# An attention GRU: transposed inputs from the host, scoring by group, and a recurrence in another order

## The chip, the core and the metric

One core of a Trainium2 chip (trn2). The metric is the device time of one execution in microseconds, from the program's first instruction to its last; the median of three runs stands for a kernel. Host work ahead of the launch is not in it.

## What is computed

```python
B, T, IN, H = 1024, 200, 128, 128                      # all float32
aw  = einsum('bti,hi->bth', targets, W_w) + W_b
att = softmax(sum(aw * history_states, -1), axis=1)     # over the 200 steps
xu, xr, xg = (history_states @ w.T + b for each of xu, xr, xg)
def step(h, t):
    u = sigmoid(xu[t] + h @ hu_w.T + hu_b) * att[t]
    r = sigmoid(xr[t] + h @ hr_w.T + hr_b)
    g = tanh(xg[t] + r * (h @ hg_w.T + hg_b))
    return (1 - u) * h + u * g
out = concat([h_last, targets[:, 0]]) @ ln2_w.T + ln2_b
```

## The kernel before

The batch of 1024 is cut in two halves (groups g) of 512 rows, so that a 512-column float32 tile fills one PSUM bank. A unit is one step of one group; 400 units make a pass over the inputs, and there are two passes.

**Scoring** (`unit_a` L269, ScalarE L411, VectorE L486). For each unit TensorE transposes the history's four 128x128 blocks (L264) into a bank, ScalarE copies that out as `histT` (L414), TensorE multiplies by `w_att` (four float32 matmuls of 129 columns, L281, which the trace counts as eight passes), and VectorE forms the four dot products with the targets (L496). The transposes of unit n+1 go ahead of the matmuls of unit n. VectorE's products of unit n must be over before TensorE's matmuls of unit n+2 start (`a_dots`), as there are two pairs of banks. Loop body: 16 units (8 steps); its last act is a copy of 8 steps of scores (L502). SP refills quarter buffers of 4 steps of one group, 1 MB each, one for history and one for targets (L193 to L199). A run in DRAM is 4 steps of 128 floats, 2 kB.

**The turn.** Maximum (L506), exponentials (L426), scaling (L524) and transposes (L309, L315) for both groups; the weights of the attention go to DRAM (L214, L216) and come back broadcast over the partitions as `att_bc` (L209), 1 MB for two steps, 8 kB per partition. TensorE also transposes the gates' weights (L302), `ln2_w` and the first targets. 

**Recurrence** (`unit`). Float32 products are made from split operands: w = w_hi + w_lo, x = x_hi + x_lo, three matmuls per product (lo*hi, hi*hi, hi*lo), so 6 products are 18 matmuls of 512 columns per unit. The groups alternate: unit n works on group n % 2. The order in a unit of TensorE (L327 to L354) is: the state's high part for u, r and hg (6), its low part for the three (L338, 3), the four history transposes of unit n+2 (L349), the history for u, candidate and r of unit n+1 (9, L323 to L325). ScalarE (L442): u, r, rounding of the other group's state `h_hi`, rounding of the history `x_hi`, tanh. VectorE (L537): reset product `rg` from the bank `hg_ps` (L541), `pre` = rg + the history's candidate bank (L544), `x_lo` (L534), `keep` (L550), u*g (L553), the new state (L555). GpSimd (L242): `ua` = u * att_bc (L247) and the state's low part `h_lo` (L251). The state lies in SBUF. SP loads history and att_bc per 4 steps (L220 to L227). Then the last linear layer (L387 to L404) in blocks of 128 columns, and two stores.

The order is written out by hand; waits on counting semaphores hold it.

## Time and profile before

| | |
|---|---|
| median of 3 runs | 2458.5 us (2457.82 to 2458.6) |
| the profiled execution, its span | 2458.4 us |
| TensorE busy | 2419.5 us, 98% |
| VectorE busy | 2060.5 us, 84% |
| ScalarE busy | 1434.9 us, 58% |
| GpSimd busy | 1020.6 us, 42% |
| DMA moved | 422.11 MB, mean 172 GB/s |

A share of busy time is a mean over stages. What limits a stage is read from the stretch alone, from its order of time and from its waits. A matmul's printed duration runs to its modelled end, so successive ones overlap; the pace is in the starts.

### The profile page before, as it was taken

The numbers are of one execution on the slowest core, as the hardware profiler recorded it, in microseconds if no ns is written. First come the engines' busy times: TensorE is split into PE (matmuls) and PEld (weight loads), VectorE is DVE, ScalarE is ACT, GpSimd is POOL, SyncE is SP. The second block draws the span as 40 slices with busy tenths as digits, with TensorE's granted clock in tenths as the row PEclk, the third lists the DMA queues.
The fourth block names the chain that finished last, engine by engine and source line by source line (L and its number), as shares of the span: only waits on it lengthen the run. The fifth ranks groups of instructions, "written<-read, shape, count | busy, mean of one in ns | idle before, by whom it ended". The sixth has DMA issues, their size and how long they took to land.

```text
span 2458.4 us, 42705 instructions
## 1 busy us (share of the span) xinstructions
PE 2419.5 (98%) x13680; PEld 2063.0 (84%) x13680; DVE 2060.5 (84%) x5651; ACT 1434.9 (58%) x2425; POOL 1020.6 (42%) x805
## 2 busy tenths in 40 slices
PE   8999999988999999999999999999999999999999
PEld 8999999987888888888888888888888888888887
DVE  6888888877888888888888888888888888888887
ACT  3444444435666666666666666666666666666665
POOL 0000000002555555555555555555555555555554
PEclk9999999999999999999999999999999999999999
DMA  9999999994322322322322323323323223223220
GB/s 357 387 387 387 387 387 387 387 368 149 137 102 102 136 102 102 136 102 102 136 95 110 136 83 122 125 83 133 115 90 136 104 101 136 102 102 136 102 103 9
DMA packets 177301, 422.11 MB, mean 172 GB/s; under 512 B 7614, under 2 KB 10687, under 8 KB 164487
## 3 DMA queue, kind: packets, MB, share of 16 engines
q1 hardware_dynamic: 177286, 421.92, 46.6%
q8 instruction: 9, 0.15, 0.0%
q14 instruction: 6, 0.04, 0.0%
HBM read 420.55 MB, written 1.34 MB: 172 GB/s over the span
## 4 chain that ended last, share of the span: by engine, by line
PE 95%; DVE 2%; issue 1%; DMA 1%; DVEq 0%; ACT 0%; SPq 0%
PE bank L281 13%; PE bank L264 13%; PE bank L325 11%; PE bank L334 11%; PE bank L338 11%; PE bank L323 11%; PE bank L335 11%; PE bank L324 11%; DVE prod_junk L496 2%; DMA hist_buf<-in_r_history_states 0%; DMA w_att<-in_L_rec_W_b 0%; DVE s_dots L496 0%; PE bank L402 0%; DVEq L486 0%; PE bank L397 0%
## 5 line engine op out<-in xcount | busy, mean ns | idle before, releaser
L247 POOL TENSOR_TENSOR ua<-u,att_bc 128x512 f32<-128x512 f32 x400 | 518.8, 1297 | 1427.5 <-ACT u L445 838.8
L496 DVE CUSTOM_DVE_ANT_0 prod_junk<-bank,targ_buf 128x128 f32<-128x128 f32 x1600 | 472.1, 353 | 82.8 <-PE bank L281 25.7
L445 ACT ACTIVATE u<-bank,bias 128x512 f32<-128x512 f32 x400 | 275.3, 688 | 434.5 <-PE bank L338 434.5
L541 DVE SCALAR_TENSOR_TENSOR rg<-bank,bias,r 128x512 f32<-128x512 f32 x400 | 300.2, 751 | 269.1 <-ACT r L447 263.3
L251 POOL TENSOR_TENSOR h_lo<-h,h_hi 128x512 fp32r<-128x512 f32 x399 | 519.7, 1303 | 0.0
L323 PE MATMUL bank<-x_hi,w_lo 128*128 128x512 f32 x1200 | 507.9, 423 | 0.0
L264 PE MATMUL bank<-ident,hist_buf 128*128 128x128 f32 x3200 | 481.7, 273 | 11.3 <-DMA hist_buf<-in_r_history_states 8.9
L334 PE MATMUL bank<-h_hi,w_hi 128*128 128x512 f32 x1200 | 476.9, 397 | 1.4 <-DVE rg L541 1.4
L325 PE MATMUL bank<-x_lo,w_hi 128*128 128x512 f32 x1200 | 478.0, 398 | 0.0
L335 PE MATMUL bank<-h_hi,w_lo 128*128 128x512 f32 x1200 | 474.4, 395 | 0.0
L324 PE MATMUL bank<-x_hi,w_hi 128*128 128x512 f32 x1200 | 473.2, 394 | 0.0
L264 PEld LDWEIGHTS bank<-ident,hist_buf 128*128 128x128 f32 x3200 | 389.0, 141 | 67.3 <-issue 9.6
L281 PE MATMUL bank<-w_att,histT 128*128 128x129 f32 x3200 | 428.4, 277 | 13.7 <-DVE s_dots L496 8.3
L414 ACT ACTIVATE histT<-bank 128x512 f32<-128x512 f32 x400 | 238.8, 597 | 327.0 <-PE bank L264 327.0
L454 ACT ACTIVATE bank<-pre,bias 128x512 f32<-128x512 f32 x400 | 277.0, 692 | 245.4 <-DVE pre L544 245.4
L281 PEld LDWEIGHTS bank<-w_att,histT 128*128 128x128 f32 x3200 | 392.4, 193 | 18.7 <-issue 18.5
L338 PE MATMUL bank<-h_lo,w_hi 128*128 128x512 f32 x1200 | 346.5, 397 | 0.0
L544 DVE TENSOR_TENSOR pre<-rg,bank 128x512 f32<-128x512 f32 x400 | 274.9, 687 | 13.8
L555 DVE TENSOR_TENSOR h<-ug,bank 128x512 f32<-128x512 f32 x400 | 274.7, 687 | 13.9
L550 DVE SCALAR_TENSOR_TENSOR bank<-ua,h 128x512 f32<-128x512 f32 x400 | 276.7, 692 | 0.0
L534 DVE TENSOR_TENSOR x_lo<-bank,x_hi 128x512 fp32r<-128x512 f32 x400 | 273.4, 683 | 3.2 <-ACT x_hi L440 3.2
L334 PEld LDWEIGHTS bank<-h_hi,w_hi 128*128 128x128 f32 x1200 | 226.9, 189 | 56.0 <-issue 1.8
(56 smaller groups left out, 2355.3 us busy)
## 6 DMA issues: line engine op xcount, KB each, us to landing
hist_buf<-in_r_history_states SPq DMA_DIRECT2D x200, 1024.0 KB, 7.3
targ_buf<-in_r_targets SPq DMA_DIRECT2D x100, 1024.0 KB, 12.3
att_bc<-att_dram SPq DMA_DIRECT2D x100, 1024.0 KB, 6.1
targ<-in_r_targets SPq DMA_DIRECT2D x1, 512.0 KB, 4.7
att_dram<-attT_lo SPq DMA_DIRECT2D x1, 512.0 KB
out_dram<-out_sb SPq DMA_DIRECT2D x2, 256.0 KB, 2.3
att_dram<-attT_hi SPq DMA_DIRECT2D x1, 288.0 KB
ln_nat<-in_L_rec_ln_w SPq DMA_DIRECT2D x1, 128.0 KB
```

The source lines that it names most:

```text
L247: nc.gpsimd.tensor_tensor(ua_sb[g][:, :], u_sb[g][:, :], att_bc[c][:, tt, g * N:(g + 1) * N], ALU.mult).then_inc(ua_done, 1)
L251: nc.gpsimd.tensor_tensor(h_lo[1 - g][:, :], h_all[1 - g][:, :], h_hi[1 - g][:, :].bitcast(F32), ALU.subtract).then_inc(hlo_done, 1)
L264: last = nc.tensor.transpose(dst[:, k * P:(k + 1) * P], hist_buf[c][:, g * HB + k, tt, :], ident[:, :])
L281: last = nc.tensor.matmul(vA[j % 2][k // 2][:, k % 2 * VC:k % 2 * VC + H + 1], histT[j % 2][:, k * P:(k + 1) * P], w_att[:, :], start=True ...
L323: nc.tensor.matmul(dst[:, :], w_lo[:, w, :], x_hi[g][:, :], start=True, stop=False)
L324: nc.tensor.matmul(dst[:, :], w_hi[:, w, :], x_hi[g][:, :], start=False, stop=False)
L325: nc.tensor.matmul(dst[:, :], w_hi[:, w, :], x_lo[g][:, :], start=False, stop=w == XG)
L334: nc.tensor.matmul(dst[:, :], w_hi[:, w, :], h_hi[g][:, :], start=w == HG, stop=False)
L335: nc.tensor.matmul(dst[:, :], w_lo[:, w, :], h_hi[g][:, :], start=False, stop=False)
L338: nc.tensor.matmul(dst[:, :], w_hi[:, w, :], h_lo[g][:, :], start=False, stop=True)\
L496: last = nc.vector.tensor_tensor_reduce(out=prod_junk[:, j % 2, k, :], in0=v[:, 0:H], in1=targ_buf[c][:, g * HB + k, tt, :], scale=1.0, sc ...
L541: nc.vector.scalar_tensor_tensor(out=rg_sb[g][:, :], in0=hg_ps[:, :], scalar=bias[:, 5:6], in1=r_sb[g][:, :], op0=ALU.add, op1=ALU.mult).t ...
```

## The change

The host hands over the history as [group, chunk of 5 steps, feature, step, 512 rows], so already transposed, and the targets as [group, chunk, partition, block, step, feature]; both give 10 kB runs per partition. The weights come transposed in one array with the biases. Chunks are 5 steps of one group (1.3 MB), four buffers for each of the two inputs.

Scoring takes group 0's 200 units, then group 1's. The matmuls read the loaded history directly. Group 0's maximum, exponentials and scaling follow its last unit; its transposes stand behind the first 20 units of group 1. Loop body: 20 units of one group. Group 1's softmax follows its last unit, and the first slots of the recurrence are issued on TensorE ahead of its transposes.

In the recurrence a slot (one unit) has the same 18 matmuls and no transposes. The reset gate's three come first, on one bank for both groups; the history for the candidate comes last in its own slot, after `reset_state` has written the reset product into that bank, and adds to it. The state lies in PSUM. tanh, u*g and the reset product work in the candidate's bank. `h_lo` is made by VectorE (`low_state`), `x_lo` by GpSimd (`split_low`), `keep` goes to SBUF, the add `pre` is gone. TensorE's two helpers wait for `u_done` and `r_done` of the slot at hand ahead of the history's matmuls for the next. The loops of the recurrence have 20 slots. SP waits, per chunk of one group, for `xl_done` and then for `ua_done`. The last layer is one matmul of 512 columns per operand and group, with its bias added at the eviction, and the output is stored transposed.

The core of the diff (removed lines are those of the listing above):

```diff
+        r_ps = bank("r_ps")
+        u_ps = [bank(f"u_ps{g}") for g in range(G)]
+        hg_ps = bank("hg_ps")
+        xg_ps = [bank(f"xg_ps{g}") for g in range(G)]
+        h_ps = [bank(f"h_ps{g}") for g in range(G)]
+        v_ps = [[h_ps[0], h_ps[1]], [hg_ps, u_ps[1]]]
+        attT_lo_ps = [r_ps, hg_ps]
+        attT_hi_ps = [u_ps[0], h_ps[1]]
...
+        hist_buf = [sb(f"hist_buf{i}", [P, TC, N]) for i in range(BUFS)]
+        targ_buf = [sb(f"targ_buf{i}", [P, KB, TC, P]) for i in range(BUFS)]
+        att_bc = [[sb(f"att_bc{g}{i}", [P, TC, N]) for i in range(2)] for g in range(G)]
...
+            with nc.Fori(1, B_ITERS, engines=(ENGINE.SP,), hint_back_edge=True) as i:
                 for c in range(2):
+                    for g in range(G):
+                        used = i * SLOTS - (SLOTS - (c + 1) * G * TC - g + 1)
+                        sp.wait_ge(xl_done, used)
+                        load_hist_at(2 * g + c, g, i * 2 + c)
+                        sp.wait_ge(ua_done, used)
+                        load_att(g, c, i * (2 * TC) + c * TC)
...
+            def split_low(n, s):
+                pool.wait_ge(xh_done, n + 1)
+                nc.gpsimd.tensor_tensor(x_lo[s % XB][:, :], x_of(s), x_hi[s % XB][:, :].bitcast(F32), ALU.subtract)\
+                    .then_inc(xl_done, 1)
+            def weigh(i, n, s):
+                t, g = s // G, s % G
+                c = t // TC % 2
+                if t % TC == 0:
+                    pool.wait_ge(att_in[g][c], (i + 1) * DMA)
                 pool.wait_ge(u_done, n + 1)
+                nc.gpsimd.tensor_tensor(ua_sb[g][:, :], u_sb[g][:, :], att_bc[g][c][:, t % TC, :], ALU.mult)\
+                    .then_inc(ua_done, 1)
+            def slot(i, j, ahead):
+                n = i * SLOTS + j
+                if ahead:
+                    split_low(n + 2, j + 2)
+                weigh(i, n, j)
...
+            def unit_a(first, i, j):
+                b = j // TC
+                n = i * BODY + (first + j)
+                if j % TC == 0:
+                    pe.wait_ge(hist_in[b], (i + (first // BODY + 1)) * DMA)
                 pe.wait_ge(a_dots, n + 1)
+                for k in range(KB):
+                    last = nc.tensor.matmul(v_ps[j % 2][k // 2][:, k % 2 * VC:k % 2 * VC + P + 1],
+                                            hist_buf[b][:, j % TC, k * P:(k + 1) * P], w_att[:, :],
                                             start=True, stop=True)
                 last.then_inc(a_v, 1)
...
+            def from_history(dst, w, s, start, stop):
+                x = s % XB
+                nc.tensor.matmul(dst[:, :], lo(w), x_hi[x][:, :], start=start, stop=False, skip_group_check=True)
+                nc.tensor.matmul(dst[:, :], hi(w), x_hi[x][:, :], start=False, stop=False, skip_group_check=True)
+                return nc.tensor.matmul(dst[:, :], hi(w), x_lo[x][:, :], start=False, stop=stop,
+                                        skip_group_check=True)
+            def state_hi(dst, w, g, start):
+                nc.tensor.matmul(dst[:, :], hi(w), h_hi[g][:, :], start=start, stop=False, skip_group_check=True)
+                nc.tensor.matmul(dst[:, :], lo(w), h_hi[g][:, :], start=False, stop=False, skip_group_check=True)
+            def state_lo(dst, w, g):
+                return nc.tensor.matmul(dst[:, :], hi(w), h_lo[g][:, :], start=False, stop=True,
+                                        skip_group_check=True)
+            def gates_of_state(n, g):
+                pe.wait_ge(hh_done, n - 1)
+                state_hi(r_ps, HR, g, False)
+                pe.wait_ge(hl_done, n - 1)
+                state_lo(r_ps, HR, g).then_inc(r_mm, 1)
+                state_hi(u_ps[g], HU, g, False)
+                pe.wait_ge(rg_done, n)
+                state_hi(hg_ps, HG, g, True)
+                state_lo(hg_ps, HG, g).then_inc(g_mm, 1)
+                state_lo(u_ps[g], HU, g).then_inc(u_mm, 1)
+            def gates_of_history(n, s, opening):
+                g = s % G
+                pe.wait_ge(xl_done, n + 1)
+                if opening:
+                    from_history(u_ps[g], XU, s, True, True).then_inc(u_mm, 1)
+                    if s > 0:
+                        pe.wait_ge(r_done, s)
+                    from_history(r_ps, XR, s, True, True).then_inc(r_mm, 1)
+                else:
+                    pe.wait_ge(u_done, n - 1)
+                    from_history(u_ps[g], XU, s, True, False)
+                    pe.wait_ge(r_done, n)
+                    from_history(r_ps, XR, s, True, False)
+            def slot(i, j, ahead):
+                n = i * SLOTS + j
+                gates_of_state(n, j % G)
+                if ahead:
+                    gates_of_history(n + 1, j + 1, False)
                 pe.wait_ge(rg_done, n + 1)
+                from_history(xg_ps[j % G], XG, j, False, True).then_inc(xg_mm, 1)
...
+            pe.wait_ge(w_lo_ready, 1)
+            pe.wait_ge(attT_lo_out, 1)
+            pe.wait_ge(attT_hi_out, 1)
+            gates_of_history(0, 0, True)
+            pe.wait_ge(a_dots, UNITS + 2)
+            gates_of_history(1, 1, True)
+            pe.wait_ge(rg_done, 1)
+            from_history(xg_ps[0], XG, 0, False, True).then_inc(xg_mm, 1)
+            att_transpose(1)
+            gates_of_history(2, 2, False)
+            pe.wait_ge(rg_done, 2)
+            from_history(xg_ps[1], XG, 1, False, True).then_inc(xg_mm, 1)
             pe.wait_ge(attT_lo_out, 2)
             pe.wait_ge(attT_hi_out, 2)
...
+            def split_high(i, n, s, first):
+                b = 2 * (s % G) + s // G // TC % 2
+                if s // G % TC == 0:
+                    act.wait_ge(hist_in[b], (i + (2 * A_ITERS + 1 + s // SLOTS)) * DMA)
+                if not first:
+                    act.wait_ge(xg_mm, n - 3)
+                nc.scalar.activation(x_hi[s % XB][:, :], x_of(s), ACT.Copy).then_inc(xh_done, 1)
...
+            def slot(i, j, ahead):
+                n, g = i * SLOTS + j, j % G
+                candidate(n - 1, 1 - g)
+                reset_gate(n, g)
+                if ahead:
+                    split_high(i, n + 2, j + 2, False)
+                update_gate(n, g)
+                round_state(n - 1, 1 - g)
...
+            def keep_part(n, g):
+                dve.wait_ge(ua_done, n + 1)
+                dve.wait_ge(h_done, n - 1)
+                nc.vector.scalar_tensor_tensor(out=keep_sb[g][:, :], in0=ua_sb[g][:, :], scalar=-1.0,
+                                               in1=h_ps[g][:, :], op0=ALU.add, op1=ALU.mult)
+            def new_part(n, g):
+                dve.wait_ge(g_done, n + 1)
+                nc.vector.tensor_tensor(xg_ps[g][:, :], ua_sb[g][:, :], xg_ps[g][:, :], ALU.mult).then_inc(ug_done, 1)
+            def state(n, g, dst):
+                dve.wait_ge(ug_done, n - 1)
+                nc.vector.tensor_tensor(dst[:, :], xg_ps[g][:, :], keep_sb[g][:, :], ALU.subtract)\
+                    .then_inc(h_done, 1)
+            def reset_state(n, g):
                 dve.wait_ge(r_done, n + 1)
+                dve.wait_ge(g_mm, n - 1)
+                nc.vector.scalar_tensor_tensor(out=xg_ps[g][:, :], in0=hg_ps[:, :], scalar=bias(B_HG),
                                                in1=r_sb[g][:, :], op0=ALU.add, op1=ALU.mult).then_inc(rg_done, 1)
+            def low_state(n, g):
+                dve.wait_ge(hh_done, n + 1)
+                nc.vector.tensor_tensor(h_lo[g][:, :], h_ps[g][:, :], h_hi[g][:, :].bitcast(F32), ALU.subtract)\
+                    .then_inc(hl_done, 1)
...
+            def slot(i, j):
+                n, g = i * SLOTS + j, j % G
+                keep_part(n - 1, 1 - g)
+                new_part(n - 1, 1 - g)
+                state(n - 1, 1 - g, h_ps[1 - g])
+                reset_state(n, g)
+                low_state(n - 1, 1 - g)
...
+        "in_hist": hist.reshape(GROUPS, N, T // TC, TC, P).transpose(0, 2, 4, 3, 1),
+        "in_targ": targ.reshape(GROUPS, N // P, P, T // TC, TC, P).transpose(0, 3, 2, 1, 4, 5),
```

## Rows read from the trace of the kernel before

**Rows 1.** The page, the chain that ended last: shares of the span by engine.

```profile
PE 95%; DVE 2%; issue 1%; DMA 1%; DVEq 0%; ACT 0%; SPq 0%
```

**Rows 2.** Busy time by stretch; then granted clock, DMA share, GB/s.

```profile
50.00:540.00 490.00, 481.74 (x4300) 477.15 (x4299) 429.60 (x2889) 213.74 (x358) 0.00 (x0) 1.00 1.05 387
560.00:580.00 20.00, 12.52 (x98) 11.53 (x97) 15.71 (x82) 9.99 (x26) 0.00 (x0) 0.85 0.37 124
1000.00:2000.00 1000.00, 1000.00 (x4729) 812.80 (x4729) 842.88 (x1291) 637.52 (x1075) 548.90 (x430) 1.00 0.30 113
...
1520.00:1524.00 4.00, 4.00 (x20) 3.23 (x20) 3.27 (x6) 2.38 (x5) 1.97 (x2) 1.00 1.02 426
```

**Rows 3.** Order of time, recurrence, TensorE and its first reader: start, us, engine, line.

```profile
1502.15 0.87 PE L338 MATMUL bank<-h_lo,w_hi 128*128 128x512 f32 x3
1502.58 0.69 ACT L445 ACTIVATE u<-bank,bias 128x512 f32<-128x512 f32 x1 [1.09 <-PE bank L338]
...
1502.85 0.60 PE L264 MATMUL bank<-ident,hist_buf 128*128 128x128 f32 x4
```

**Rows 4.** Order of time, the same unit, ScalarE, GpSimd and VectorE.

```profile
1503.17 0.68 ACT L447 ACTIVATE r<-bank,bias 128x512 f32<-128x512 f32 x1
...
1503.42 1.29 POOL L247 TENSOR_TENSOR ua<-u,att_bc 128x512 f32<-128x512 f32 x1 [2.17 <-ACT u L445]
...
1503.74 0.63 ACT L450 ACTIVATE h_hi<-h 128x512 fp32r<-128x512 f32 x1
...
1503.95 0.75 DVE L541 SCALAR_TENSOR_TENSOR rg<-bank,bias,r 128x512 f32<-128x512 f32 x1 [0.66 <-ACT r L447]
...
1504.68 1.29 POOL L251 TENSOR_TENSOR h_lo<-h,h_hi 128x512 fp32r<-128x512 f32 x1
...
1505.94 0.69 DVE L550 SCALAR_TENSOR_TENSOR bank<-ua,h 128x512 f32<-128x512 f32 x1
...
1506.54 0.68 DVE L553 TENSOR_TENSOR ug<-ua,bank 128x512 f32<-128x512 f32 x1
...
1507.26 0.69 DVE L555 TENSOR_TENSOR h<-ug,bank 128x512 f32<-128x512 f32 x1
```

**Rows 5.** Order of time, 592 to 594 us: TensorE behind a wait for VectorE.

```profile
592.37 0.75 DVE L541 SCALAR_TENSOR_TENSOR rg<-bank,bias,r 128x512 f32<-128x512 f32 x1 [5.83 <-issue]
...
593.27 0.47 PE L334 MATMUL bank<-h_hi,w_hi 128*128 128x512 f32 x1 [1.38 <-DVE rg L541]
```

**Rows 6.** Order of time, scoring at 300 us and its last units on VectorE.

```profile
300.27 1.06 PE L281 MATMUL bank<-w_att,histT 128*128 128x129 f32 x8
...
301.37 0.20 DVE L502 COPY scores<-s_dots 128x64 f32 x1
...
302.12 0.36 DVE L496 CUSTOM_DVE_ANT_0 prod_junk<-bank,targ_buf 128x128 f32<-128x128 f32 x1 [0.56 <-DVE scores L502]
...
568.66 0.35 DVE L496 CUSTOM_DVE_ANT_0 prod_junk<-bank,targ_buf 128x128 f32<-128x128 f32 x1
...
568.94 0.35 DVE L496 CUSTOM_DVE_ANT_0 prod_junk<-bank,targ_buf 128x128 f32<-128x128 f32 x1
...
569.28 0.36 DVE L496 CUSTOM_DVE_ANT_0 prod_junk<-bank,targ_buf 128x128 f32<-128x128 f32 x1
```

**Rows 7.** Order of time, TensorE's first instruction and its longest stop in scoring.

```profile
6.79 1.09 PE L264 MATMUL bank<-ident,hist_buf 128*128 128x128 f32 x4 [6.79 <-DMA hist_buf<-in_r_history_states]
...
547.13 1.44 PE L281 MATMUL bank<-w_att,histT 128*128 128x129 f32 x5 [5.43 <-issue]
```

**Rows 8.** Order of time, the turn: maximum, load of the weights, first weighting.

```profile
570.85 1.82 DVE L506 TENSOR_REDUCE neg_max<-scores 128x8 f32<-128x1600 f32 x1
...
585.25 1.97 SPq L209 DMA_DIRECT2D att_bc<-att_dram  x4
...
590.15 1.29 POOL L247 TENSOR_TENSOR ua<-u,att_bc 128x512 f32<-128x512 f32 x1 [588.68 <-DMA att_bc<-att_dram]
```

**Rows 9.** Order of time, the last eviction ahead of the last store.

```profile
2454.95 0.69 DVE L567 COPY out_sb<-bank 128x512 f32<-128x512 f32 x1 [3.18 <-PE bank L402]
```

More of the change, by code:

```diff
@@ new lines, in _ @@
+            with nc.Fori(0, A_ITERS, engines=(ENGINE.PE,), hint_back_edge=True) as i:
+                for j in range(BODY):
+                    unit_a(0, i, j)
+            pe.wait_ge(w_hi_ready, 1)
+            for g in range(G):
+                nc.tensor.matmul(xg_ps[g][:, :], hi(XU), w_hi[:, 0:N], start=True, stop=True, skip_group_check=True)
+            for j in range(BODY):
+                unit_a(T, 0, j)
+            att_transpose(0)
+            with nc.Fori(1, A_ITERS, engines=(ENGINE.PE,), hint_back_edge=True) as i:
+                for j in range(BODY):
+                    unit_a(T, i, j)
@@ L399, in _ @@
-            for g in range(HALVES):
-                pe.wait_ge(h_done, T * HALVES + 1 + g)
-                for k in range(HB):
-                    last = nc.tensor.matmul(fin_ps[g][:, k * P:(k + 1) * P], h_all[g][:, k * P:(k + 1) * P],
-                                            ln2_T[:, 0:H], start=False, stop=k == HB - 1)
-                last.then_inc(fin_mm, 1)
+            for j in range(2, SLOTS):
+                slot(0, j, True)
+            with nc.Fori(1, B_ITERS - 1, engines=(ENGINE.PE,), hint_back_edge=True) as i:
+                for j in range(SLOTS):
+                    slot(i, j, True)
@@ new lines, in _ @@
+            act.wait_ge(bias_ready, 1)
+            reset_gate(0, 0)
+            split_high(0, 2, 2, True)
+            update_gate(0, 0)
+            candidate(0, 0)
+            evict_att(1)
+            reset_gate(1, 1)
+            split_high(0, 3, 3, True)
+            update_gate(1, 1)
+            round_state(0, 0)
+            for j in range(2, SLOTS):
+                slot(0, j, True)
+            with nc.Fori(1, B_ITERS - 1, engines=(ENGINE.Activation,), hint_back_edge=True) as i:
+                for j in range(SLOTS):
+                    slot(i, j, True)
@@ new lines, in _ @@
+            nc.vector.tensor_tensor(gate_bias[:, 1:2], bias(B_XR), bias(B_HR), ALU.add).then_inc(bias_ready, 1)
+            with nc.Fori(1, A_ITERS, engines=(ENGINE.DVE,), hint_back_edge=True) as i:
+                dve.wait_ge(a_sum, i)
+                for j in range(BODY):
+                    unit_a(0, i, j)
+            softmax_max(0)
+            softmax_scale(0)
+            dve.wait_ge(a_sum, A_ITERS)
+            for j in range(BODY):
+                unit_a(T, 0, j)
+            evict_att(0)
@@ new lines, in _ @@
+            opening_reset(0)
+            evict_att(1)
+            opening_state(0)
+            opening_reset(1)
+            low_state(0, 0)
+            opening_state(1)
+            reset_state(2, 0)
+            low_state(1, 1)
+            for j in range(3, SLOTS):
+                slot(0, j)
+            with nc.Fori(1, B_ITERS - 1, engines=(ENGINE.DVE,), hint_back_edge=True) as i:
+                for j in range(SLOTS):
+                    slot(i, j)
+            for j in range(SLOTS - 1):
+                slot(B_ITERS - 1, j)
```

654 lines of the change are left out of this document (261 added, 393 removed).

## The prediction

> **What bounds the kernel now.** I read the chain that ended last, then busy time by stretch, then the order of time inside one unit of each stage. The chain is TensorE for 95% [rows 1]. By stretch [rows 2] there are two stages. Scoring (to about 570 us) has TensorE 98% busy at the full granted clock and, at the same time, the DMA engines full (share 1.05, 387 GB/s); VectorE is at 88%. The recurrence (585 to 2452 us) has TensorE at 100%, 4729 matmuls in 1000 us or 22 each 4.65 us, and 113 GB/s. So a unit of the recurrence (one step of one half batch) costs 4.65 us of TensorE, and 400 of them 1860 of the 2458 us.
>
> Inside a unit [rows 3] three matmuls of 512 columns take 0.87 us, the last of them 0.40, so they start each 0.235 us. Eighteen are 4.22 us; what is left of the 4.65 us, 0.43 us, is the four history transposes. VectorE has 6 operations there, ScalarE 5, GpSimd 2; in the windows they are 84%, 64% and 55% busy.
>
> **The recurrence.** Per unit the change removes 4 transposes (0.43 us on the bounding engine) and, from VectorE, the add `pre` and the history's `x_lo`; the state's low part comes over from GpSimd, and the history's goes to it. Counts: TensorE 18 matmuls = 4.22 us; VectorE 5 operations, independent ones starting each 0.60 us, a dependent one 0.72 later [rows 4], 3.2 us; ScalarE still 5, some 2.9; GpSimd 2 x 1.27 = 2.5. TensorE stays the longest, so the floor is 4.22 us. But the history's candidate product now comes last, on top of the reset product, and must wait for it. So I lay out a slot from the start of its first matmul, in handovers read from rows.
>
> TensorE: reset gate from the state 0 to 0.70, u 1.17, hg 1.88, u low 2.11, history for u and r of the next unit to 3.52, then the history for the candidate 3.52 to 4.22. A matmul's start to ScalarE's start on its result is 0.43 [rows 3]; ScalarE to VectorE 0.10, ScalarE to GpSimd 0.15, GpSimd 1.27 from start to start [rows 4]; VectorE to a TensorE that waits 0.15, and the first matmul after such a wait is 0.08 longer [rows 5].
>
> Loop one, candidate to candidate: tanh 0.69, +0.10, u*g, 0.72 later the state, 0.60 later the reset product, 0.75 long, +0.15, then 0.55 to the third matmul's start and 0.43 = 3.99 us. It has 0.23 to spare.
>
> Loop two goes over GpSimd. The third matmul (state low for r) starts at 0.47; the reset sigmoid 0.90; the history's rounding 0.59 later, 1.49 to 2.12; GpSimd's low part 2.27; the weighting of u behind it 3.54 to 4.84; to VectorE 0.10 (unseen; the bounds are 0.03 and 0.15, I take ScalarE's); `keep` 4.94, u*g 5.54, state 6.26, reset product 6.86 to 7.61; TensorE may start the candidate's history at 7.76. By its own pace it is there at 4.22 + 3.52 = 7.74. So the two tie. If TensorE really waits there, the loop closes, from third matmul to third matmul, at 7.76 + 0.78 (the candidate's three) + 0.47 (the next slot's first two) - 0.47 = 8.54 us for two slots, 4.27 each.
>
> Not shown before: an operation of VectorE that reads and writes PSUM. Lower end: as `keep`, which writes PSUM, 0.69 against 0.69. Upper end: as the slowest with PSUM in it, the reset product at 0.75, so 0.07 more on each of three, 0.2 per two slots: 4.37 per slot. A gain is excluded, since TensorE's 4.22 is under it. I take 4.27, near the `keep` row. Hidden by TensorE and at nothing: the state's rounding and low part (ready at 4.37 of the slot, wanted at 4.69; without that cover a slot would grow by 0.3), ScalarE's order, the hist and att transfers, now 1.3 MB each and fewer (DMA share 0.30 before), past SP's two queued waits per chunk.
>
> **The scoring.** TensorE loses its 4 transposes, keeps 8 passes; ScalarE loses the eviction `histT`. A unit took 490 / 358 = 1.37 us (the window's histT count [rows 2]); without the transposes' 0.43 TensorE then has about 0.9 us, VectorE has its four products: 0.28 between starts, 0.34 to the next unit's, 1.17 us [rows 6]. With two buffers there is also a loop of two units: the fourth product starts at 0.83, done 0.36 later, TensorE +0.15, its 8 passes 1.06 + 0.08, +0.04 to VectorE = 2.52, or 1.26 us a unit. That is longer than 1.17 and I take it. The copy of the scores costs 0.20 us and 0.56 of idle time, per 20 units instead of per 16: 20 x 0.8 = 16. So 400 x 1.26 + 16 = 520 us.
>
> The DMA has to bring 524 kB per unit: 1.355 us at 387 GB/s. The host's layout makes runs of 10 kB per partition in place of 2 kB. The nearest row is att_bc's, 8 kB runs: 426 GB/s in four full microseconds, 1520 to 1524 [rows 2]. At 426 a unit is 1.23 us and the DMA is just hidden behind compute; at 387, the lower end (runs don't matter, or the transfer is cut in 2 kB rows), the stage is DMA bound. I take 426, as its run length is nearest. The Trainium skill (DMA: Bandwidth & Descriptors, Where 436 GB/s comes from) has the HBM side bind such loads at about 358 GB/s; by that the layout would gain nothing. Both windows lie above it, so the trace disagrees.
>
> Beginning: TensorE began at 6.79, the first hist chunk's landing [rows 7]; hist is now 1.3 MB and the target chunk as much behind it, at 3 us each: VectorE starts at about 10.8. The softmax of group 0 now stands inside scoring and stops VectorE for half of a 1.82 us maximum, four exponentials and four scalings: an estimate of 5.5 us (the turn's 14.4 us from the maximum to the load [rows 8] hold both groups' softmax, the transposes and the store), which DMA can use but compute cannot. The 5.43 us of "issue" on leaving the loop [rows 7] I keep once. Scoring ends at 10.8 + 520 + 5.5 + 5.4 = 542 (570 before).
>
> **The turn.** Before, from 570.4 (the last unit starts at 569.28 [rows 6]) to GpSimd's first weighting at 590.15, 19.8 us [rows 8]: softmax of both halves, transposes, store, load, landing. Now only group 1's is there: half the maximum and half the exponentials, -2.5 us. But its transposes are queued on TensorE behind unit 0's and 1's history and the wait for unit 0's reset product, some 12 matmuls at half clock, ScalarE's table load and GpSimd's two splits: about +7. The weighting of unit 1 is at 24.5, its state, rounding, low part 3.8 later: slot 3 starts at 28.4, and with a cold TensorE I count 30. Queued behind this wait on VectorE are the state of unit 1 and the reset product of unit 2, for which TensorE's slot 2 waits.
>
> **End.** The last slot: no history ahead, so 3.1 to the reset product, 0.9 TensorE, 0.7 tanh, 1.4, then one product per group (about 1), 0.7, and 2.8 us for the store [rows 9]: 11.
>
> **Sum.** 542 + 30 + 396 x 4.27 (1691) + 11 = 2274 us. It stands against the profiled execution's 2458.4 span, which agrees with the median 2458.5.
>
> **Rivals.** *The handover loop is longer than TensorE* (13%). For: the tie of 7.74 and 7.76, and ends of seven handovers that were hidden before. The Trainium skill (VectorE: DVE Perf Modes, The DRAIN you can't avoid) says that the next operation does not start until the pipe is empty; the trace has a start each 0.60 us behind operations of 0.69 [rows 4], so the trace disagrees. As a mechanism of this kernel: if operations that keep PSUM in place start only when the one ahead has ended, `keep`, u*g and state cost 0.09 more each, on top of the upper end: 4.37 + 0.13 = 4.5, times 396 with the rest 583: 2365. Against: a PSUM operand at either side changed no spacing there.
>
> *The DMA stays at 387* (15%, held in the forecast's 72, since it changes the time little): stream start 2.5 + 210 MB at 387 (543) + the last chunk's five units 6 = 552 instead of 542, total 2284. Against: att_bc's 426 [rows 2]; for: it reads few rows of DRAM over and over, hist doesn't.
>
> *Scoring's TensorE drops its clock* (4%), as it now idles 0.3 us in each unit. In the window 560 to 580, 12.5 us busy of 20, the granted clock was 0.85, with its two levels 1.2 and 2.4 GHz mixed. All of scoring at 1.2: a set of passes takes some 0.9 us more (an estimate from the 0.90 at full clock), one set per loop of two units, +0.45 a unit, +180 us: 2454. Against: idle pieces there were several microseconds.
>
> *Slower: the recurrence loses the clock* (3%). The one new wait, for the reset product, stands in each slot. A slot at 1.2 GHz costs 8.4 us, 4.2 more; 185 us of gain are gone when 44 of the 396 slots run so, and half of them give 3100 us. Against: behind a wait of 1.38 us the matmuls kept their pace [rows 5], and the waits I forecast are under 0.1 us.
>
> *It doesn't do what it says* (2%): the transposes' 0.43 us come back as idle time in each slot, 542 + 30 + 396 x 4.65 (1841) + 11 = 2424. For that loop two would have to be 0.8 us longer than I read it from rows. *Better than forecast* (6%): scoring at VectorE's 1.17 and slots at 4.22 with no wait: 510 + 28 + 1671 + 10 = 2219.
>
> **Numbers.** My forecast, with its bounds, has 72%: 4.22 to 4.37 a slot and 525 to 556 for scoring give 2237 to 2328. The range goes to 2225 and 2345, taking a part of the cases on both sides. About 0.2% (5 us) is what a measurement of this kernel can tell from no change. Faster 0.95, same 0.01, slower 0.04.
>
> **What would show it.** Right: 18 matmuls per slot and a pace of 0.235; waits of TensorE only on the reset product, under 0.1 us; scoring with DMA under 1.05 share at about 400 GB/s and VectorE waiting for TensorE 0.1 us per unit; `keep` waiting for GpSimd. Wrong: granted clock under 1.00 in 600 to 2200; VectorE's operations in place over 0.75 us; TensorE waiting for a DMA through scoring; a slot over 4.4 us.

## The result: 2249.7 us, and the profile after

The changed kernel takes **2249.71 us** (median of 4 runs, 2249.24 to 2250.41) against 2458.52 of the kernel before on the same chip: ratio 0.9146, 95% interval 0.9134 to 0.9157. Forecast: 2274, range 2225 to 2345. The profiled execution took 2249.24, its span is 2247.3.

The page of the kernel after: busy time, DMA rate in 40 slices, packets, the chain that ended last.

```profile
span 2247.3 us, 34210 instructions
PE 2147.3 (96%) x10408; PEld 1745.5 (78%) x10408; DVE 1809.0 (80%) x5236; ACT 1227.2 (55%) x2020; POOL 1019.6 (45%) x806
...
GB/s 403 424 425 424 398 274 424 424 425 295 134 95 142 138 97 142 135 99 144 130 103 145 126 108 144 121 113 144 117 117 145 112 117 149 107 117 154 103 94 11
DMA packets 47281, 422.22 MB, mean 188 GB/s; under 512 B 5256, under 2 KB 5384, under 8 KB 6296
...
PE 83%; DVE 10%; issue 3%; DMA 3%; ACT 0%; DVEq 0%; POOL 0%; SPq 0%; POOLq 0%; ACTq 0%
```

The same bytes come in a quarter of the packets (177301 before), scoring loads at 424 to 425 GB/s in place of 387, and the chain has 10% of VectorE in it, which answers to [rows 1]. One slice stands out: the sixth, 274 GB/s. Busy time by stretch, against [rows 2] (columns: PE, PEld, DVE, ACT, POOL busy with counts, granted clock, DMA share, GB/s):

```profile
50.00:240.00 190.00, 171.31 (x1208) 146.05 (x1208) 175.63 (x1215) 0.00 (x0) 0.00 (x0) 1.00 1.01 425
240.00:290.00 50.00, 41.56 (x284) 36.37 (x282) 42.85 (x290) 1.89 (x8) 0.00 (x0) 0.93 0.76 317
290.00:520.00 230.00, 193.09 (x1339) 165.01 (x1337) 194.87 (x1343) 0.60 (x1) 0.00 (x0) 0.96 0.97 404
...
1000.00:2000.00 1000.00, 1000.00 (x4289) 803.26 (x4288) 796.30 (x1192) 725.85 (x1191) 606.94 (x478) 1.00 0.34 126
```

In the recurrence 4289 matmuls start in 1000 us, one each 0.233 us: **4.197 us a slot of 18** (before 4.65, with the four transposes). It is these starts that leave TensorE no gap; the busy time of 1000 us alone wouldn't show it, as printed durations of 0.39 us overlap at a pace of 0.233. Scoring has TensorE at 90% and VectorE at 92%: neither is full, which is what a loop of handovers looks like.

**A slot of the recurrence.** Timeline, from the start of slot 1500.72 (start, duration, engine, operation, idle time and its releaser); the answer to [rows 3] and [rows 4]:

```profile
1500.72 0.39 PE L305 MATMUL r_ps<-h_hi,w_hi 128*128 128x512 f32 x1
...
1501.28 0.69 DVE L529 SCALAR_TENSOR_TENSOR keep<-ua,h_ps 128x512 f32<-128x512 f32 x1 [0.56 <-POOL ua L239]
...
1501.62 0.69 ACT L416 ACTIVATE r<-r_ps,gate_bias 128x512 f32<-128x512 f32 x1
...
1501.88 0.69 DVE L534 TENSOR_TENSOR xg_ps<-ua,xg_ps 128x512 f32<-128x512 f32 x1
...
1502.20 0.62 ACT L401 ACTIVATE x_hi<-hist_buf 128x512 fp32r<-128x512 f32 x1
...
1502.90 1.29 POOL L230 TENSOR_TENSOR x_lo<-hist_buf,x_hi 128x512 fp32r<-128x512 f32 x1 [1.66 <-ACT x_hi L401]
...
1504.14 1.30 POOL L239 TENSOR_TENSOR ua<-u,att_bc 128x512 f32<-128x512 f32 x1
...
1505.47 0.69 DVE L529 SCALAR_TENSOR_TENSOR keep<-ua,h_ps 128x512 f32<-128x512 f32 x1 [0.55 <-POOL ua L239]
...
1507.41 0.75 DVE L544 SCALAR_TENSOR_TENSOR xg_ps<-hg_ps,w_nat,r 128x512 f32<-128x512 f32 x1
...
1508.41 0.40 PE L299 MATMUL xg_ps<-x_hi,w_lo 128*128 128x512 f32 x1
```

This is loop two of the prediction, with real numbers: reset sigmoid at +0.90 (forecast 0.90), rounding +1.48 (1.49), GpSimd's low part +2.18 (2.27), weighting +3.42 (3.54), `keep` +4.75 (4.94), reset product over at +7.44 (7.61). TensorE turns to the candidate's history at +7.69, its own pace (4.20 + 3.49); the product, with 0.15 of handover as in the prediction, was there at 7.59 (at 7.50 with the 0.06 that the experiments below show). The tie was broken in TensorE's favour. Who waits for whom, 620 to 2200 us (total us, times, longest):

```profile
POOL x_lo L230 <- ACT x_hi L401: 623.0, 376, 2.6
ACT xg_ps L412 <- PE xg_ps L301: 346.3, 376, 0.9
DVE keep L529 <- POOL ua L239: 213.3, 374, 0.7
...
PEld xg_ps L299 <- DVE xg_ps L544: 3.3, 18, 0.2
```

`keep` waits for GpSimd in each slot, as forecast; TensorE waits for the reset product in 18 of 376.

**Scoring.** TensorE at 100 us, then at the change of groups and in the gap behind it:

```profile
100.73 1.16 PE L267 MATMUL h_ps<-w_att,hist_buf 128*128 128x129 f32 x8 [0.18 <-DVE s_dots L473]
...
103.18 1.16 PE L267 MATMUL h_ps<-w_att,hist_buf 128*128 128x129 f32 x8 [0.18 <-DVE s_dots L473]
...
271.17 2.09 PE L267 MATMUL h_ps<-w_att,hist_buf 128*128 128x129 f32 x8 [4.69 <-DVE s_dots L473]
...
312.27 1.01 PE L267 MATMUL h_ps<-w_att,hist_buf 128*128 128x129 f32 x3 [16.13 <-DMA hist_buf<-in_hist]
```

Two units take 103.18 - 100.73 = 2.45 us (forecast 2.52). Group 0's softmax stops TensorE for 4.69 us. And at 296 us it stops for 16.13 us on a load: this goes with the slice of 274 GB/s, and nothing in the prediction says so. SyncE's queue shows why (its DMA issues, 250 to 313 us):

```profile
265.30 0.33 SPq L151 DMA_DIRECT2D targ_buf<-in_targ  x1
...
296.37 0.35 SPq L176 DMA_DIRECT2D att_dram<-attT_lo  x1
...
300.72 0.34 SPq L154 DMA_DIRECT2D hist_buf<-in_hist  x1
```

For 35 us SP issues no load of the history or the targets. `store_att(0)` stands in its program ahead of group 1's refill loop and waits for the transposes of group 0's weights; these stand on TensorE behind group 1's first 20 units. Those units use up what is buffered, and the refills that should follow them are queued behind the store.

**The turn**, against [rows 8]:

```profile
543.50 0.98 DVE L485 TENSOR_REDUCE neg_max<-scores 128x4 f32<-128x800 f32 x1
...
550.05 0.76 PE L299 MATMUL u_ps<-x_hi,w_lo 128*128 128x512 f32 x1 [8.16 <-POOL x_lo L230]
...
555.38 0.60 PE L276 MATMUL hg_ps<-ident,scores 128*128 128x128 f32 x4
...
559.47 0.82 SPq L164 DMA_DIRECT2D att_bc<-att_dram  x2
...
566.06 1.26 POOL L239 TENSOR_TENSOR ua<-u,att_bc 128x512 f32<-128x512 f32 x1 [6.83 <-DMA att_bc<-att_dram]
...
570.22 0.63 PE L305 MATMUL r_ps<-h_hi,w_hi 128*128 128x512 f32 x1
```

The transposes do stand behind the history of units 0 and 1, the weights are on their way at 559.47, and unit 1 is weighted 23.0 us after the end of scoring (VectorE's last product, 543.1). Slot 3 begins at 570.22, 27.1 us after it.

### The profile page after: what moved, and what is told of

The parts are those of the page before. It is cut to its first block, busy times and chain, and to the rows that moved or that the text cites. A ratio compares the mean times of both kernels' runs of the same rounds, so it can differ in the third digit from the quotient of the medians.

```text
span 2247.3 us, 34210 instructions
## 1 busy us (share of the span) xinstructions
PE 2147.3 (96%) x10408; PEld 1745.5 (78%) x10408; DVE 1809.0 (80%) x5236; ACT 1227.2 (55%) x2020; POOL 1019.6 (45%) x806
## 4 chain that ended last, share of the span: by engine, by line
PE 83%; DVE 10%; issue 3%; DMA 3%; ACT 0%; DVEq 0%; POOL 0%; SPq 0%; POOLq 0%; ACTq 0%
DVE prod_junk L473 8%; PE h_ps L267 8%; PE r_ps L309 4%; PE xg_ps L299 4%; PE r_ps L299 4%; PE u_ps L306 4%; PE hg_ps L306 4%; PE u_ps L309 4%; PE r_ps L301 4%; PE xg_ps L301 4%; PE hg_ps L305 4%; PE u_ps L305 4%; PE u_ps L300 4%; PE r_ps L305 4%; PE hg_ps L309 4%; PE u_ps L299 4%
## 5 line engine op out<-in xcount | busy, mean ns | idle before, releaser
L230 POOL TENSOR_TENSOR x_lo<-hist_buf,x_hi 128x512 fp32r<-128x512 f32 x400 | 518.6, 1297 | 1207.7 <-ACT x_hi L401 1207.7
L412 ACT ACTIVATE xg_ps<-xg_ps,w_nat 128x512 f32<-128x512 f32 x400 | 264.8, 662 | 368.9 <-PE xg_ps L301 368.9
L529 DVE SCALAR_TENSOR_TENSOR keep<-ua,h_ps 128x512 f32<-128x512 f32 x398 | 273.7, 688 | 225.7 <-POOL ua L239 225.7
L549 DVE TENSOR_TENSOR h_lo<-h_ps,h_hi 128x512 fp32r<-128x512 f32 x398 | 275.3, 692 | 103.8 <-ACT h_hi L426 100.0
L421 ACT ACTIVATE u<-u_ps,gate_bias 128x512 f32<-128x512 f32 x400 | 276.7, 692 | 78.0 <-PE u_ps L309 78.0
L544 DVE SCALAR_TENSOR_TENSOR xg_ps<-hg_ps,w_nat,r 128x512 f32<-128x512 f32 x398 | 298.6, 750 | 1.3 <-PE hg_ps L309 1.3
L416 ACT ACTIVATE r<-r_ps,gate_bias 128x512 f32<-128x512 f32 x400 | 276.3, 691 | 21.9 <-PE r_ps L301 4.0
L538 DVE TENSOR_TENSOR h_ps<-xg_ps,keep 128x512 f32<-128x512 f32 x396 | 277.0, 700 | 13.5
L534 DVE TENSOR_TENSOR xg_ps<-ua,xg_ps 128x512 f32<-128x512 f32 x398 | 274.5, 690 | 0.7 <-ACT xg_ps L412 0.6
L401 ACT ACTIVATE x_hi<-hist_buf 128x512 fp32r<-128x512 f32 x400 | 248.7, 622 | 0.0
## 6 DMA issues: line engine op xcount, KB each, us to landing
hist_buf<-in_hist SPq DMA_DIRECT2D x160, 1280.0 KB, 10.8
```

What stands on the lines that cost most here:

```text
L230: nc.gpsimd.tensor_tensor(x_lo[s % XB][:, :], x_of(s), x_hi[s % XB][:, :].bitcast(F32), ALU.subtract)\
L416: nc.scalar.activation(r_sb[g][:, :], r_ps[:, :], ACT.Sigmoid, bias=gate_bias[:, 1:2])\
L421: nc.scalar.activation(u_sb[g][:, :], u_ps[g][:, :], ACT.Sigmoid, bias=gate_bias[:, 0:1])\
L538: nc.vector.tensor_tensor(dst[:, :], xg_ps[g][:, :], keep_sb[g][:, :], ALU.subtract)\
L544: nc.vector.scalar_tensor_tensor(out=xg_ps[g][:, :], in0=hg_ps[:, :], scalar=bias(B_HG), in1=r_sb[g][:, :], op0=ALU.add, op1=ALU.mult).the ...
L549: nc.vector.tensor_tensor(h_lo[g][:, :], h_ps[g][:, :], h_hi[g][:, :].bitcast(F32), ALU.subtract)\
```

## The experiments

Each was timed beside the kernel before, which took 2457.87 to 2459.9 us there, so differences under some 2 us are not read; unless noted the edit is to the changed kernel. First scoring.

**SyncE's order.** In the changed kernel:

```diff
                 load_targ(b, 1, b)
-            store_att(0)
             with nc.Fori(1, A_ITERS, engines=(ENGINE.SP,), hint_back_edge=True) as i:
                 ...
+            store_att(0)
```

> Edit: SP stores group 0's attention weights after group 1's refill loop instead of ahead of it. Theory (SP's queue): in the changed kernel's trace SP issues no load from 265.3 to 300.7 us, as it stands at the wait for group 0's transposes, which TensorE runs only behind 20 units of group 1; VectorE then waits 18.1 us for the targets. Without it: 2249.7 - 18 = 2232 us (2228 to 2236), and no wait for a DMA over 3 us behind 290 us. Rival (the bytes were late anyway, scoring is bound by the DMA): scoring can't end earlier, under 5 us gained, and the waits for targets come back spread over the units.

2233.6 us (2232.81 to 2233.88), ratio 0.908 (0.9065 to 0.9095): 16.1 less. The DMA wait is gone and scoring's maximum starts at 527.45 in place of 543.50, so the whole gain is made there. The stall was the order of one queue. This version is the base of the next three, and of the turn's.

**Run length.** The host's layout with runs of 2 and 2.5 kB per partition, the loads' bytes unchanged:

```diff
-                sp.dma_start(hist_buf[b][:, :, :], hist[g, c, :, :, :]).then_inc(hist_in[b], DMA)
+                sp.dma_start(hist_buf[b][:, :, :], hist[g, c, :, :, :].rearrange("t p n -> p t n")).then_inc(hist_in[b], DMA)
...
-        "in_hist": hist.reshape(GROUPS, N, T // TC, TC, P).transpose(0, 2, 4, 3, 1),
+        "in_hist": hist.reshape(GROUPS, N, T // TC, TC, P).transpose(0, 2, 3, 4, 1),
```

> Edit on top of e1: the host lays history out as [group, chunk, step, feature, row] and targets as [group, chunk, block, partition, step, feature], so that the runs are 2 kB and 2.5 kB instead of 10 kB; same bytes, same number of DMAs. Theory (run length sets the rate): 387 GB/s as in the kernel before, or up to 395 as half the rows are 2.5 kB; scoring is DMA bound at 1.33 to 1.355 us a unit and ends at 540 to 552 instead of 525: 15 to 27 us over e1. Rival (compute sets the pace, the DMA has room at either length): equal to e1 within 3 us, with DMA share under 1.

2267.03 us, ratio 0.9219 (0.9203 to 0.9234), 33.4 more than its base. By stretch:

```profile
50.00:240.00 190.00, 161.46 (x1138) 137.36 (x1138) 165.72 (x1144) 0.00 (x0) 0.00 (x0) 1.00 1.04 391
```

and SyncE's queue ahead of and in the turn, against issues of 0.33 us each above:

```profile
525.71 5.15 SPq L154 DMA_DIRECT2D hist_buf<-in_hist  x1
...
548.72 10.18 SPq L148 DMA_DIRECT2D hist_buf<-in_hist  x4
```

391 GB/s, against 387 before the change: run length it is. Scoring's maximum starts at 553.33, 25.9 later than in its base, as expected. The rest I had not expected: an issue takes SyncE up to 5.15 us instead of 0.33 with 159921 packets to send (the line of x4 spans four issues and what lies between them), the recurrence's first chunks are asked for late, ScalarE waits for `hist_buf` 9.3 us, and from the maximum to unit 1's weighting pass 31.2 us instead of 22.6.

**Is the DMA the bound of scoring?** The refills of the targets cut to 16 bytes per partition (scores of all but the first chunks are then computed on old targets):

```diff
-                sp.dma_start(targ_buf[b][:, :, :, :],
-                             targ[g, bass.ds(c, 1), :, :, :, :].rearrange("a p k t i -> p (a k) t i"))\
+                sp.dma_start(targ_buf[b][:, 0, 0, 0:4],
+                             targ[g, bass.ds(c, 1), :, 0, 0, 0:4].rearrange("a p i -> p (a i)"))\
```

> Edit on top of e1: the refills of targets move 16 bytes per partition instead of 10 kB, so scoring works on old targets, and half of its bytes are gone. Theory (the two-unit loop TensorE to VectorE and back sets the pace, 1.225 us a unit in the trace at 100 us, plus the copy of scores): equal to e1 within 6 us, what goes being the waits for the first chunks. Rival (DMA bound at 425 GB/s, 1.234 us a unit): VectorE's own 1.17 shows, 15 to 25 us under e1.

2226.1 us in one run, 7.5 less than the base and 1.5 more of a gain than I allowed:

```profile
50.00:240.00 190.00, 170.46 (x1206) 145.78 (x1207) 174.58 (x1215) 0.00 (x0) 0.00 (x0) 1.00 0.59 210
```

Half the traffic, and the same pace: 1206 passes of TensorE in 190 us where the base has 1210. DMA share 1.01 looked like a bound and was not one in this stretch: the loop between VectorE and TensorE sets the pace, the transfers just keep up. The gain lies outside it. Around the change of groups, from 240 to 290 us, this run has 288 passes and the base 262, at a DMA share of 1.00.

**More buffers for that loop.** Scores' products go to four pairs of PSUM banks instead of two; the bias products of the candidate and group 0's transposes move, as the banks they used are now taken:

```diff
-        v_ps = [[h_ps[0], h_ps[1]], [hg_ps, u_ps[1]]]
+        v_ps = [[h_ps[0], h_ps[1]], [hg_ps, u_ps[1]], [xg_ps[0], xg_ps[1]], [r_ps, u_ps[0]]]
...
-                    last = nc.tensor.matmul(v_ps[j % 2][k // 2][:, k % 2 * VC:k % 2 * VC + P + 1],
+                    last = nc.tensor.matmul(v_ps[j % 4][k // 2][:, k % 2 * VC:k % 2 * VC + P + 1],
```

> Edit on top of e1: four pairs of banks for scoring's products instead of two, so TensorE may run four units ahead. Theory (loop of two units at 1.225 with the copies on top, DMA's 1.234 just under it): the loop is cut, VectorE could go at 1.17, but the DMA at 425 GB/s now holds it at 1.234: 4 to 12 us under e1, waits of VectorE for TensorE gone and waits for targets in their place. Rival one (VectorE alone bounds): no change against e1. Rival two (neither DMA nor VectorE is near): 20 us or more under e1.

2224.53 us, ratio 0.9043 (0.9028 to 0.9059), 9.1 less. VectorE now waits for targets, 24.8 us in 40 waits, at 424 GB/s. The loop is broken and the DMA is the next bound, right behind it.

The 9.1 us hide two larger numbers. Scoring's maximum starts at 510.69, 16.8 us earlier than in the base, and the turn gives 8.1 of them back: slot 3 begins 34.8 us after the maximum (545.52) instead of 26.7. ScalarE is now early for the recurrence's first history:

```profile
518.36 0.63 ACT L404 ACTIVATE x_hi<-hist_buf 128x512 fp32r<-128x512 f32 x1 [3.26 <-DMA hist_buf<-in_hist]
524.53 0.63 ACT L404 ACTIVATE x_hi<-hist_buf 128x512 fp32r<-128x512 f32 x1 [5.54 <-DMA hist_buf<-in_hist]
```

**The turn.** Group 1's transposes on TensorE, and their evictions, ahead of unit 0's history (base: SyncE's new order):

```diff
             pe.wait_ge(attT_hi_out, 1)
+            att_transpose(1)
             gates_of_history(0, 0, True)
             ...
-            att_transpose(1)
             gates_of_history(2, 2, False)
```

> Edit on top of e1: group 1's attention transposes go on TensorE ahead of the first history matmuls, and their two evictions ahead of the first gates. Theory: in the turn everything waits for att_bc of group 1 (GpSimd weights unit 1 at 566.1 us, 6.8 us of waiting); the store can start at about 550.5 instead of 556.8: 4 to 6 us under e1, 2228 to 2230. Rival (the late start of slot 0, which the transposes now delay on TensorE, costs as much): within 1 us of e1's 2233.6.

2223.86 us, ratio 0.9043 (0.9028 to 0.9058), 9.7 less, nearly twice the expectation: unit 1 is weighted at 542.77 instead of 550.02. The start of slot 3, first in the base and then here, shows what I had left out:

```profile
554.18 0.63 PE L305 MATMUL r_ps<-h_hi,w_hi 128*128 128x512 f32 x1
```

```profile
546.31 0.39 PE L305 MATMUL r_ps<-h_hi,w_hi 128*128 128x512 f32 x1
```

It comes 7.9 us earlier, and the slot then takes 4.20 us instead of 6.04. In the base TensorE had stood still for 5.78 us just before, and its granted clock from 554 to 560 us is 0.65; here that stop is gone. 7.9 and 1.8 are the 9.7.

Now the recurrence. The question is what holds a slot at 4.20: TensorE's count or the loop over GpSimd.

**Two matmuls more per slot** (20; the first history matmul of u and of r is issued twice, and as the second starts the bank anew the result stays):

```diff
                 x = s % XB
+                if start:
+                    nc.tensor.matmul(dst[:, :], lo(w), x_hi[x][:, :], start=True, stop=False, skip_group_check=True)
```

> Edit of the changed kernel: in each slot of the recurrence the first history matmul of u and of r is issued twice (the second starts the bank anew, so the numbers stay), 20 matmuls per slot. Theory (TensorE's matmul count sets the slot, 0.233 us each): slot 4.20 + 2 x 0.233 = 4.67 us, 396 x 0.467 = 185 us over 2249.7: 2434 us. Rival (the handover loop over GpSimd sets it at 4.20 and TensorE has room beside it): under 100 us more.

2436.8 us (one run, as the next three). 4287 matmuls in 1000 us, 4.665 a slot: each one is paid in full.

**Three fewer** (u without its history product, which is left out):

```diff
-                state_hi(u_ps[g], HU, g, False)
+                pe.wait_ge(u_done, n - 1)
+                state_hi(u_ps[g], HU, g, True)
...
-                    from_history(u_ps[g], XU, s, True, False)
```

> Edit of the changed kernel: u is computed without the history's product, 15 matmuls per slot, so TensorE's own count is 3.50 us. Theory of the tie: the loop over GpSimd (reset gate, rounding and splitting of the history, weighting of u, keep, u*g, state, reset product, candidate's history) is what comes next; with the handovers of the changed kernel's trace (7.59 us from a slot's start to the point where TensorE may start the candidate's history of the next slot, then 3 matmuls, and 2 before the third) it closes at about 8.37 us for two slots: 4.15 to 4.2 a slot, 2230 to 2250 us. Rival (the loops have room, TensorE alone is the bound): 3.5 to 3.6 a slot, near 1980 us.

2231.06 us: three matmuls of 18 gone for 19 us. The window, and one of the waits of 620 to 2200 us:

```profile
1000.00:2000.00 1000.00, 907.63 (x3611) 649.93 (x3610) 805.07 (x1204) 740.09 (x1204) 609.42 (x482) 1.00 0.34 126
```

```profile
PEld xg_ps L299 <- DVE xg_ps L543: 311.6, 380, 1.2
```

TensorE now waits for the reset product in all slots. 15 x 1000 / 3611 = 4.154 us a slot, 8.31 for two: this is loop two, bare. It lies 0.08 under TensorE's 8.39. The handover that closes it can now be read:

```profile
1501.17 0.75 DVE L543 SCALAR_TENSOR_TENSOR xg_ps<-hg_ps,w_nat,r 128x512 f32<-128x512 f32 x1
...
1501.98 0.50 PE L299 MATMUL xg_ps<-x_hi,w_lo 128*128 128x512 f32 x1 [0.67 <-DVE xg_ps L543]
```

0.06 us from VectorE's end to TensorE's start, where [rows 5] had 0.15.

**GpSimd 0.36 later** (an operation of 128 columns more between its two):

```diff
                     split_low(n + 2, j + 2)
+                pool.wait_ge(junk_done, n + 1)
+                nc.gpsimd.tensor_tensor(pool_junk[:, :], ident[:, :], ident[:, :], ALU.mult).then_inc(junk_done, 1)
                 weigh(i, n, j)
```

> Edit of the changed kernel: one more GpSimd operation (128 columns, result unused) per slot between the history's low part and the weighting of u, about 0.4 us. Theory of the tie: about 0.1 us of it falls into the slack, the rest lengthens the loop of two slots, which closes at 8.37 + 0.4 = 8.8 us or so: 4.35 to 4.42 a slot, 60 to 90 us more. Rival (GpSimd has room, its idle time 1.64 us per slot takes it): within 3 us of 2249.7.

2303.66 us, +54. The timeline of GpSimd has the weighting 0.36 behind it:

```profile
1504.00 0.40 POOL L249 TENSOR_TENSOR pool_junk<-ident 128x128 f32<-128x128 f32 x1
1504.36 1.30 POOL L241 TENSOR_TENSOR ua<-u,att_bc 128x512 f32<-128x512 f32 x1
```

Slots of 18 x 1000 / 4151 = 4.336: two are 8.67 = 8.31 + 0.36, to the hundredth. My expectation came out too high because it took the loop at 8.37 and the operation at 0.4: 0.10 for two slots, 20 us in all.

**GpSimd's two operations swapped**, with the 15 matmuls:

```diff
+                weigh(i, n, j)
                 if ahead:
                     split_low(n + 2, j + 2)
-                weigh(i, n, j)
```

> Edit of e6 (15 matmuls): GpSimd weights u ahead of splitting the history, so that the loop over the reset gate, the history's rounding and splitting is cut. Theory: the loop that is left for the candidate (tanh, u*g, state, reset product, three matmuls) closes at 3.96, and the one over the update gate (u's last matmul at 2.3 of the slot, sigmoid 0.69, weighting 1.3, keep, u*g, state, reset product, then the candidate's history) is now longer for being cut by fewer matmuls ahead: 3.95 to 4.1 a slot, 50 to 100 us under e6. Rival (the loop over GpSimd was not what held e6): no change against e6.

2161.39 us, 69.7 less: a slot is 15 x 1000 / 3772 = 3.977. The split ahead of the weighting was what made the loop long; the weighting's place behind it costs nothing only while TensorE has 18 matmuls. What is left is near loop one: from tanh to tanh it takes 3.87 us where it is bare (1503.64 to 1507.51), forecast 3.99.

**The seeding undone**: the reset product goes to SBUF, the history starts the candidate's bank, VectorE adds the two, a sixth operation per slot.

```diff
-                pe.wait_ge(rg_done, n + 1)
-                from_history(xg_ps[j % G], XG, j, False, True).then_inc(xg_mm, 1)
+                from_history(xg_ps[j % G], XG, j, True, True).then_inc(xg_mm, 1)
...
+                nc.vector.tensor_tensor(xg_ps[g][:, :], rg_sb[g][:, :], xg_ps[g][:, :], ALU.add).then_inc(pre_done, 1)
```

> Edit of the changed kernel: the seeding alone is undone. The reset product goes to SBUF, TensorE's history for the candidate starts its bank and waits for nothing of VectorE, and VectorE adds the two (sixth operation) ahead of tanh. Theory: TensorE's count stays 18, but tanh starts 0.7 us later in the slot and ScalarE's order puts reset sigmoid, rounding, update sigmoid and the state's rounding behind it; the state's low part then comes at about 4.85 of the slot and TensorE wants it at 4.67: 4.3 to 4.4 us a slot, 40 to 80 us over 2249.7. Rival (seeding bought nothing, removing the transposes was all): within 5 us.

2266.32 us, ratio 0.9215 (0.9199 to 0.923), +16.6: less than I expected. Its window, and its wait:

```profile
1000.00:2000.00 1000.00, 1000.00 (x4240) 777.72 (x4239) 930.28 (x1414) 675.58 (x1177) 601.14 (x472) 1.00 0.33 122
```

```profile
PEld r_ps L311 <- DVE h_lo L558: 81.0, 372, 0.3
```

VectorE is 93% busy, and waiting for the state's low part makes each slot 0.05 us longer (4.245). So the mechanism was the expected one, its size not: the order after is good enough to carry a sixth operation almost for free. It also says what the seeding is worth: 0.05 of the 0.45 us that a slot became shorter. The other 0.40 came with the transposes' leaving and the rest of the new order, which no run takes apart.

**And the reset sigmoid ahead of tanh** (on top of the last one):

```diff
-                candidate(n - 1, 1 - g, seeded)
                 reset_gate(n, g)
+                candidate(n - 1, 1 - g, seeded)
```

> Edit of e10: ScalarE takes the reset gate's sigmoid ahead of the other group's tanh. Theory (it was ScalarE's order behind the later tanh, not the sixth operation of VectorE): the reset sigmoid is back at 0.90 of the slot, the add is hidden, and the slot is TensorE's 4.20 again or up to 4.25: 2250 to 2270 us. Rival (VectorE's six operations, 3.9 us with its waits, hold it): no better than e10.

2425.75 us, ratio 0.9864 (0.9848 to 0.988), +159. My expectation failed. The window and the timeline:

```profile
1000.00:2000.00 1000.00, 1000.00 (x3874) 694.60 (x3873) 844.86 (x1291) 636.95 (x1077) 545.73 (x430) 1.00 0.31 113
```

```profile
1500.51 0.50 PE L311 MATMUL r_ps<-h_lo,w_hi 128*128 128x512 f32 x1
...
1501.04 0.69 ACT L420 ACTIVATE r<-r_ps,gate_bias 128x512 f32<-128x512 f32 x1 [1.31 <-PE r_ps L311]
...
1501.63 0.65 ACT L416 ACTIVATE xg_ps<-xg_ps,w_nat 128x512 f32<-128x512 f32 x1
...
1502.31 0.70 DVE L538 TENSOR_TENSOR xg_ps<-ua,xg_ps 128x512 f32<-128x512 f32 x1 [0.67 <-ACT xg_ps L416]
...
1504.41 0.69 DVE L558 TENSOR_TENSOR h_lo<-h_ps,h_hi 128x512 fp32r<-128x512 f32 x1
...
1505.16 0.50 PE L311 MATMUL r_ps<-h_lo,w_hi 128*128 128x512 f32 x1
```

Tanh of one half batch is queued behind a sigmoid of the other that waits for r's last matmul, and r's matmuls wait for the state that this tanh makes. A loop of two slots has become one of a single slot: matmul 1500.51 to matmul 1505.16, 4.65 us, a chain of operations and handovers without slack. TensorE's busy time reads 1000 of 1000 us here too, with 3874 starts instead of 4240: only the count gives the waits away. I had priced the swap by the operation's length instead of by the loop that it closes.

**All that helped**: SyncE's order, four pairs of banks, the turn's order.

> Edit: e4 and the turn's moves of e12 together. Theory (scoring and turn are ahead of one another, the gains add): e4's 2224.5 less e12's gain over e1, 2218 to 2221 us. Rival (scoring ends earlier but the last history loads, DMA bound, don't, and the turn then waits for them): above 2222.

**2217.77 us** (2217.76 to 2218.31), ratio 0.9018 (0.9003 to 0.9033): 31.9 us under the changed kernel, 241 under the kernel before on that chip. The gain of the turn adds to that of the banks, 6.8 of its 9.7 us. ScalarE's wait for the first history is still there (9.9 us), which is the rival of my expectation in part; that it takes the missing 2.9 us is not shown.

## Why the prediction held, and where its steps failed

The sum by its own terms, forecast and measured: scoring's end 542 and 543.1, turn 30 and 27.1 (slot 3 begins at 570.22), 396 slots 1691 and 1666.3 (the last slot begins at 2236.50), end 11 and 10.8. 2274 against 2247.3; the slots make 25 us of it. The forecast's turn holds 1.6 us for a cold TensorE; in the trace they lie in slot 3, which takes 5.70 us.

- **The slot, 4.27, was mis-sized; it measures 4.197.** The two loops and the tie were the right mechanism: undoing or lengthening either (20 matmuls, 15, GpSimd later) moves the time as `max` of 8.39 and 8.31 says. Too long were the handovers that no row had shown. ScalarE to GpSimd took 0.08 (1502.20 + 0.62 to 1502.90) where I had 0.15, GpSimd to VectorE 0.03 (1504.14 + 1.30 to 1505.47) for 0.10, GpSimd start to start 1.24 for 1.27: 0.17 us, which brings 8.54 to 8.37. For the middle one I named bounds of 0.03 and 0.15 and took 0.10; the lower bound was the truth. The run with 15 matmuls has the rest of the way to its 8.31: VectorE to a waiting TensorE is 0.06 for 0.15, and the candidate's three behind it take 0.80 for 0.78. The 0.15 was read from a single row. The floor too was 0.02 lower than 4.22: matmuls start each 0.233, where 14 starts of the kernel before, 1503.52 to 1506.80, give 0.234; why is open.
- **VectorE's operations in place in PSUM** measured 0.69, 0.70 and 0.75 us: the lower end, which I took. `keep` and u*g start 0.60 apart (1501.28, 1501.88). The Trainium skill (VectorE: DVE Perf Modes, The DRAIN you can't avoid) has the next operation wait until the pipe is empty, and adds that one that is not held starts earlier. The prediction used the first half alone; the trace agrees with the second, 0.60 behind operations of 0.69.
- **Scoring's end was right by luck: its errors cancel.** Missed: SyncE's wait ahead of group 1's refills, 18.1 us (VectorE's wait for `targ_buf`; TensorE's is 16.13). The prediction asks what SP's queued waits cost in the recurrence, and puts that at nothing; for scoring it asks nothing of the kind, so `store_att(0)` and the refills behind it have no term in the sum. Against it, the two-unit loop is 2.45 and not 2.52 (the handover again) and with the copies a group takes 254.8 us (265.3 - 10.5) where I had 260, the softmax 4.7 for 5.5, and the 5.4 of "issue" did not come again. 10.5 + 254.8 + 4.7 + 18.1 + 255 = 543.1. The missed wait alone would have shown as 18 us.
- **The DMA by run length was right**: forecast 426, measured 425, and 391 when the runs are cut again. The Trainium skill (DMA: Bandwidth & Descriptors, Where 436 GB/s comes from) has the HBM side bind at about 358, and sets beside it a measured 425 for 16 MB; both windows lie over the first figure, so the trace disagrees with it and agrees with the second.
- **Where the bound of scoring lies** was right: the loop, with the DMA just under it (the same pace when half the traffic goes; when the loop is opened VectorE waits for targets).
- **The turn** was right in sum: weighting of unit 1 at 23.0 (24.5), slot 3 at 27.1 (28.4 before the allowance for a cold TensorE). Moving the transposes ahead gives 9.7 us, more than the +7 that I had for all that stands around them.
- **The rivals.** The longer handover loop: VectorE's operations didn't slow. The DMA at 387: no. Clock in scoring: 1.00 from 50 to 240 us, in spite of 10% idle; it fell only behind the two stops. Clock in the recurrence: 1.00, and 1.00 even with TensorE at 907 of 1000 us. That the transposes' time would come back as idle time: a slot is 18 starts 0.233 apart and nothing else.

## What to carry to other kernels

Lay out every loop with two numbers, its length and its slack against the bounding engine, and move an operation only after asking which loop it closes: swapping two neighbours gave 70 us in GpSimd's queue (at 15 matmuls) and lost 159 in ScalarE's. For each wait added or moved, list what stands behind it in the same queue, the DMA queue included; here one line of SyncE's program cost 16 us and no engine's own order showed it. A DMA share of 1.01 says that transfers are busy, not that they are the bound; halve the traffic to know. TensorE's busy time of 100% says as little: count the starts.

Not tried: the weights' way over DRAM (store, load, 6.83 us of waiting) replaced by something else, earlier loads of the recurrence's first history, and GpSimd's other order with all 18 matmuls.
